# One reciprocal for the denominators of four heads and four query chunks, spread by TensorE

**Trace summary.** How to read it: one execution, slowest core, us unless ns; L and a number is a source line. 1 busy time by engine, 2 the same in 40 slices (tenths; PEclk the granted TensorE clock), 3 DMA queues, 4 the chain that set the end, 5 groups by cost and what they waited for, 6 DMA issues and landing times.

```text
span 1765.7 us, 34177 instructions
## 1 busy us (share of the span) xinstructions
PE 1517.6 (86%) x11577; PEld 661.3 (37%) x11577; DVE 1249.1 (71%) x3199; ACT 1036.4 (59%) x2258; POOL 808.5 (46%) x728
## 2 busy tenths in 40 slices
PE   2685798999889988999899998999899998889876
PEld 1352453245333543345333542345333533232221
DVE  5564579667886789668986789667976778577532
ACT  2372474667557765677557755677567765736532
POOL 5156346434645456354734556354734461513142
PEclk9996699999999999999999999999999999989875
DMA  6752451136212532136212622145212620201010
GB/s 232 239 151 63 140 162 41 49 104 173 67 46 61 157 110 65 46 107 164 71 37 74 184 75 60 52 120 148 71 34 85 186 77 7 61 13 37 1 36 7
DMA packets 139646, 159.38 MB, mean 90 GB/s; under 512 B 16256, under 2 KB 101072, under 8 KB 138576
## 3 DMA queue, kind: packets, MB, share of 16 engines
q1 hardware_dynamic: 135376, 148.79, 28.9%
q0 software_dynamic: 4096, 8.40, 1.7%
HBM read 115.96 MB, written 40.85 MB: 89 GB/s over the span
## 4 chain that ended last, share of the span: by engine, by line
PE 54%; DVE 19%; issue 9%; ACT 7%; POOL 5%; DMA 3%; SPq 3%; POOLq 0%; DVEq 0%; ACTq 0%
PE banks L438 52%; DVE negmax L839 8%; ACT probs L1188 2%; ACT hm L1257 2%; POOL h_lo L1442 1%; DVE pack L846 1%; DVE xs L1007 1%; DVE h L1072 1%; PE banks L695 1%; POOL xslots L1376 1%; DVE h L1067 1%; DMA qkc<-relm 1%; DVE scr L835 1%; DMA xslots<-kp 1%; DMA wt<-wexp 1%
## 5 line engine op out<-in xcount | busy, mean ns | idle before, releaser
L1188 ACT ACTIVATE probs<-banks 128x512 f32<-128x512 f32 (+3 forms) x1216 | 580.9, 534 | 383.5 <-PE banks L438 374.5
L839 DVE TENSOR_REDUCE negmax<-banks 128x1 f16<-128x512 f32 x768 | 492.7, 685 | 127.5 <-PE banks L438 122.6
L835 DVE CUSTOM_DVE_ANT_0 scr<-banks,mask_row 128x384 bf16<-128x384 f32 (+3 forms) x512 | 230.0, 486 | 163.9 <-PE banks L438 161.4
L438 PE MATMUL banks<-kp,qs 32*128 32x512 f16 (+3 forms) x1024 | 243.9, 359 | 64.5 <-DMA kp<-relk 26.7
L438 PE MATMUL banks<-probs,vp 128*32 128x512 f32 (+3 forms) x2048 | 241.5, 545 | 1.4 <-POOL probs L1354 1.4
L438 PE MATMUL banks<-qs,kp 32*128 32x512 f16 (+3 forms) x1024 | 215.4, 351 | 20.2 <-ACT probs L1188 15.3
L1382 POOL TENSOR_TENSOR hl<-hm,hh 128x512 f16<-128x512 f32 x120 | 139.1, 1159 | 153.6 <-DVE hh L1002 153.6
L1402 POOL TENSOR_TENSOR psums<-psums,probs 128x1024 f32<-128x1024 f32 x64 | 149.1, 2354 | 110.5 <-PE banks L438 110.5
L1257 ACT ACTIVATE hm<-banks,wt 128x128 f32<-128x128 f32 x480 | 137.5, 374 | 85.7 <-PE banks L438 84.9
L1442 POOL TENSOR_TENSOR h_lo<-h,h_hi 128x512 f16<-128x512 f32 x96 | 111.9, 1187 | 155.5 <-DVE h_hi L1080 105.5
L438 PE MATMUL banks<-qkc 97*128 97x512 f16 (+1 forms) x512 | 169.0, 401 | 12.9 <-DMA qkc<-pack 4.3
(11 more groups left out here) (209 smaller groups left out, 2463.9 us busy)
## 6 DMA issues: line engine op xcount, KB each, us to landing
wt<-wexp SPq DMA_DIRECT2D x120, 258.0 KB, 3.0
wt<-wexp SPq DMA_DIRECT2D x120, 256.0 KB, 3.0
qkc<-relm SPq DMA_DIRECT2D x96, 128.0 KB, 3.2
qs<-relq SPq DMA_DIRECT2D x64, 128.0 KB, 2.7
kp<-relk SPq DMA_DIRECT2D x64, 128.0 KB, 2.9
relm<-halves SPq DMA_DIRECT2D x32, 256.0 KB, 2.1
xg<-xslots SPq DMA_DIRECT2D x24, 256.0 KB, 2.9
yslots<-yv SPq DMA_DIRECT2D x24, 256.0 KB, 3.6
```

The lines of the kernel that those rows point to most:

```text
L438: return nc.tensor.matmul(psum[rows_, bank, cols_], lhsT, rhs, start=start, stop=stop)
L835: v.tensor_tensor_reduce(scr[:, s, 0:kw], psum[:, SCO + s, 0:kw], mask_row[:, T - kw:T], -1.0, 3e38, ALU.add, ALU.min, negmax[:, g.n % 2, ...
L839: v.tensor_reduce(negmax[:, g.n % 2, c, h:h + 1], psum[:, SCO + s, 0:kw], AX.X, ALU.max, negate=True).then_inc(sem("max"), 1)
L1188: a.activation(keys(g, c)[:, 2 * pair + s, q0:T], psum[:, TRA + s, q0:T], ACT.Exp, scale=SCALE[main(g)]).then_inc(sem("exp"), 1)
```

**Timings so far.**

| | before |
|---|---|
| time, median of 3 runs | 1766.61 us (1764.49 to 1771.63) |
| profiled execution: its time, span | 1767.44 us, 1765.7 us |
| TensorE matmul busy | 1517.6 us, 86% |
| VectorE busy | 1249.1 us, 71% |
| ScalarE busy | 1036.4 us, 59% |
| GpSimd busy | 808.5 us, 46% |
| mean granted TensorE clock | 0.943 |
| chain that ended last, by engine | TensorE 54%, VectorE 19%, issue 9%, ScalarE 7%, GpSimd 5% |
| VectorE's wait for TensorE ahead of row maxima (both kinds) | 161.4 + 122.6 us |
| TensorE's weight loads waiting for row maxima (both kinds) | 172.8 + 57.2 us |

**Reference program.**

```python
def _mha(xq, xkv, Win, bi, Wout, bout, nh):            # nh = 4, hd = 32
    q = (xq @ Win[:, :h] + bi[:h]).reshape(b, sq, nh, hd).transpose(0, 2, 1, 3)
    k = (xkv @ Win[:, h:2 * h] + bi[h:2 * h]).reshape(b, sk, nh, hd).transpose(0, 2, 1, 3)
    v = (xkv @ Win[:, 2 * h:] + bi[2 * h:]).reshape(b, sk, nh, hd).transpose(0, 2, 1, 3)
    probs = jax.nn.softmax(einsum('bhqd,bhkd->bhqk', q, k) / sqrt(hd), axis=-1)
    ctx = jnp.einsum('bhqk,bhkd->bhqd', probs, v)
    return ctx.transpose(0, 2, 1, 3).reshape(b, sq, h) @ Wout + bout
...
causal_ctx = _mha(hidden_states, hidden_states, ca_Win, ...)
ctx = ctx * (1.0 - CAUSAL_W) + causal_ctx * CAUSAL_W
meta_ctx = _mha(ctx, ctx, mc_Win, ...)
ctx = ctx * (1.0 - META_W) + meta_ctx * META_W
return ctx @ Wo + bo
```

**Change tried.** The denominator matmuls use a band of ones, `band`, so that chunk `tc` of 128 queries lands in rows 8*tc to 8*tc+7 of each head's 32 rows: the result is one tile of 128 rows by 128 columns instead of 512. VectorE inverts that tile with one instruction into `rf`. A new TensorE step, `ca_wide` and `mc_wide`, picks one row of `rf` for each head and chunk with a column of the identity, broadcast to 32 columns, and writes 512 columns to bank N again. VectorE multiplies `oc` by that bank, in place of GpSimd's product with `r_b`. Two waits that guarded `r_b` go, and the new step joins the order of bank N. With a start 80 slots apart, `ca_wide` (140) and `ca_mul` (141) of one batch stand beside `k0` (-19, so slot 141) of the batch two later, which uses the same bank.

```diff
-      "ca_div": 136, "ca_mul": 141,
+      "ca_div": 136, "ca_wide": 140, "ca_mul": 141,
...
-      "mc_div": 249, "mc_mul": 250, "mc_o": 254,
+      "mc_div": 249, "mc_wide": 250, "mc_mul": 251, "mc_o": 254,
...
-N_USES = [..., "caq", "cak"]
+N_USES = [..., "caq", "cak", "ca_wide", "mc_wide"]
...
                         own("n", "den", g.n)
-                        for part_ in (keys(g, c), psums):
+                        for part_, tc in [(part_, tc) for part_ in (keys(g, c), psums) for tc in range(NC)]:
                             for h in range(GH):
-                                last = mm(N, slice(0, T), ones[:, :], part_[:, h, :], part_ is not psums, part_ is psums,
+                                last = mm(N, slice(0, P), band[:, 24 - 8 * tc:56 - 8 * tc], part_[:, h, ch(tc)],
+                                          part_ is not psums and tc == 0, part_ is psums and tc == NC - 1,
                                           rows_=slice(32 * h, 32 * h + 32))
...
                 def mixing(G):                                  # TensorE
                     for name in ("ca", "mc"):
+                        if (b := due(G, f"{name}_wide")) is not None:
+                            taken(pe, "n", "den", MAIN[name, b, 0].n)
+                            own("n", f"{name}_wide", b)
+                            for tc in range(NC):
+                                for h in range(MH):
+                                    row = C("ident")[:, 32 * h + 8 * tc:32 * h + 8 * tc + 1].broadcast_to([P, 32])
+                                    last = mm(N, ch(tc), row, rf[:, :], True, True, rows_=slice(32 * h, 32 * h + 32))
+                            last.then_inc(sem("n_full"), 1)
                         if (b := due(G, f"{name}_o")) is not None:
-                            pe.wait_ge(sem("oc"), OCS[f"{name}_mul", b] + 1)
+                            taken(pe, "n", f"{name}_wide", b)
...
                     if (b := due(G, "k0r_out")) is not None:    # VectorE
-                        if b >= 2:
-                            dve.wait_ge(sem("oc"), OCS["ca_mul", b - 2] + 1)
                         turned(b, "k0r", r_b, "sin")
...
                 def mixing(G):                                  # VectorE
                     for kind in ("ca", "mc"):
-                        for k in range(NC):
-                            if (b := due(G - k, f"{kind}_div")) is not None:
-                                g = MAIN[kind, b, 0]
-                                if k == 0:
-                                    full(dve, "n", "den", g.n)
-                                    if kind == "ca" and b + 2 < B:
-                                        dve.wait_ge(sem("rope"), ROPES["q0_sum", b + 2] + 1)
-                                ins = v.reciprocal(r_b[:, ch(k)], psum[:, N, ch(k)])
-                                if k == NC - 1:
-                                    ins.then_inc(sem("n_taken"), 1)
+                        if (b := due(G, f"{kind}_div")) is not None:
+                            full(dve, "n", "den", MAIN[kind, b, 0].n)
+                            v.reciprocal(rf[:, :], psum[:, N, 0:P]).then_inc(sem("n_taken"), 1)
+                        if (b := due(G, f"{kind}_mul")) is not None:
+                            full(dve, "n", f"{kind}_wide", b)
+                            dve.wait_ge(sem("out_taken"), MAIN[kind, b, 0].n + 1)
+                            v.tensor_tensor(out=oc[:, :], in0=oc[:, :], in1=psum[:, N, :], op=ALU.mult).then_inc(sem("n_taken"), 1)
...
-                def mixing(G):                                  # GpSimd
-                    for kind in ("ca", "mc"):
-                        if (b := due(G, f"{kind}_mul")) is not None:
-                            g = MAIN[kind, b, 0]
-                            taken(pool, "n", "den", g.n)
-                            pool.wait_ge(sem("out_taken"), g.n + 1)
-                            p_.tensor_tensor(out=oc[:, :], in0=oc[:, :], in1=r_b[:, :], op=ALU.mult).then_inc(sem("oc"), 1)
```

More of the change, by code:

```diff
@@ L124 @@
       "caq_out": 78, "caq_low": 79, "caq_send": 80, "cak": 79, "cak_out": 79, "cak_low": 82, "cak_send": 82,
-      "ca_spread": 109, "cav": 112, "cav_out": 113, "v1": 129, "v1_out": 130, "bo": 100, "ca_div": 136, "ca_mul": 141,
+      "ca_spread": 109, "cav": 112, "cav_out": 113, "v1": 129, "v1_out": 130, "bo": 100, "ca_div": 136, "ca_wide": 140, "ca_mul": 141,
       "ca_o": 142, "ca_o_out": 144, "gelu1": 151, "gelu2": 166, "f3": 171, "f3_out": 173, "f3_add": 172, "back1": 181,
       "ctx": 181, "mcq": 205, "mcq_out": 205, "mcq_low": 207, "mcq_send": 209, "mck": 207, "mck_out": 208, "mck_low": 209,
-      "mck_send": 212, "mc_spread": 217, "mcv": 220, "mcv_out": 221, "mc_div": 249, "mc_mul": 250, "mc_o": 254,
+      "mck_send": 212, "mc_spread": 217, "mcv": 220, "mcv_out": 221, "mc_div": 249, "mc_wide": 250, "mc_mul": 251, "mc_o": 254,
       "mc_o_out": 255, "ctx2": 256, "wo1": 257, "wo1_out": 257, "store": 258}
@@ L208 @@
           + ["xT0", "lat", "v1"])
-N_USES = ["k0", "k0r", "pos"] + [("y", q) for q in range(NC)] + ["q0", "q0r", "xT1", "cg", "q1", "k1", "caq", "cak"]
+N_USES = ["k0", "k0r", "pos"] + [("y", q) for q in range(NC)] + ["q0", "q0r", "xT1", "cg", "q1", "k1", "caq", "cak", "ca_wide", "mc_wide"]
 SPLITS = [("q0_sum", "q0", 0, 32), ("k0_sum", "k0", 1, 32), ("q1_out", "q1", 0, 32), ("k1_out", "k1", 1, 32),
@@ L215 @@
 XNS = numbered(["x_norm", "x1_norm"])
-OCS = numbered(["ca_mul", "mc_mul"])
 ROPES = numbered(["q0_sum", "k0_sum"])
@@ L286, in build @@
         mask_row = sb("mask_row", [P, T], BF16)
-        ones = sb("ones", [P, 32])
+        band = sb("band", [P, 56])
+        rf = sb("rf", [P, P])
         neghalf = sb("neghalf", [P, NC])
@@ L1137, in set_up @@
                     nc.vector.tensor_scalar(mod_bias[:, :], r_b[:, 0:1], 0.5, None, ALU.mult).then_inc(sem("s_set"), 1)
-                nc.vector.memset(ones[:, :], 1.0)
+                nc.vector.memset(band[:, 0:24], 0.0)
+                nc.vector.memset(band[:, 24:32], 1.0)
+                nc.vector.memset(band[:, 32:56], 0.0)
                 nc.vector.memset(ones16[:, :], 1.0)
@@ L1482, in _ @@
                     ffn(G)
-                    mixing(G)
             @block.sync
```

**Predicted.** VectorE was taken to bound stretches with causal groups, TensorE those with meta groups. Saving 10 us in causal groups and 1.5 at the end, less 6 in meta groups, gave about 5 us saved: 1761 us, range 1744 to 1776.

**Outcome.** The edit cost 0.82% of the run time.

| | before | after |
|---|---|---|
| time, median of 16 runs each | 1766.21 us (1762.58 to 1772.93) | 1781.73 us (1770.18 to 1792.89) |
| ratio, 95% interval | | 1.0082 [1.0061, 1.0103] |
| profiled execution: time, span | 1767.44, 1765.7 us | 1788.6, 1786.9 us |
| TensorE matmul busy, instructions | 1517.6 us, 11577 | 1545.3 us, 12857 |
| VectorE busy | 1249.1 us | 1217.2 us |

The account below looks back on a forecast made before the run.

Parts of the forecast that it names:

- 12 us for the wait: Slot 141, six of eight causal groups: TensorE stalls about 2 us because the shared bank's product queues behind VectorE's score reductions.
- eight causal groups at 2.85: Causal groups: 2.85 us leave saturated VectorE; after the stall, six groups save 0.8 us each and two save 2.8.
- the end at 1.5: Program end, first reciprocal to projection: 4.78 us shrink to 0.95 + 1.1 to 2.0 + 0.69, plus slower denominators; 1.5 saved.
- 6 for the meta groups: Meta groups, paced by TensorE: it gains 1.3 us of work, about 0.4 comes back; 7 times 0.9 lost.
- the 0.68 us product: Each of 16 groups: a product added to VectorE, 0.68 us, estimated from its other 512-column operations.
- TensorE's spreading in the causal groups: 16 float32 matmuls of 128 columns added to TensorE in each group, about 0.9 to 1.2 us.
- Splitting the denominators' matmuls in four: Denominator matmuls on TensorE, each group: splitting them in four adds 0.2 to 0.4 us.
- The strongest way to the other side: Stall eats the whole causal gain, all 16 groups pay TensorE's 1.3 us: 1785 us; slower overall was given 0.17.

**Why the prediction was wrong.**

The main cause of the slowdown is a wait that the change puts into the order of a shared PSUM bank. VectorE's new product is queued behind the row maxima of slot 141, and TensorE's key projection of a later batch needs the bank in the same slot. TensorE is idle 2.06 us, six times, and the granted clock falls to 0.50 (1.2 GHz) behind five of these waits. With the spreading (TensorE's new step) and the product moved two slots earlier, and nothing else, the kernel took 1755.97 us, a ratio of 0.9951 against 1.0082 as changed: the wait and what follows it are 0.0131 of 1766, 23 us (18 to 29 by the intervals). With the same wait and one VectorE operation of 0.68 us ahead of it put into the kernel before, six times, and no matmul added, it took 1792.57 us (ratio 1.0149). Cause and effect are shown both ways.

The forecast was 1761 us, and 1781.73 was measured. Two terms of its sum make up the 21 us: it had 12 us for the wait, which cost 23, and its other terms come to 18 us saved (eight causal groups at 2.85, the end at 1.5, less 6 for the meta groups), where the kernel without the wait saved 0.49% of 1764, 8.6 us.

Point by point:

- **VectorE sets the pace in the stretch with a causal group, so 2.85 us of reciprocals count in full.** This step failed. VectorE was busy 33.12 of 35 us there, but a queue with hardly a gap is not yet the thing that everything waits for. With three of four reciprocals left out of the kernel before and all else kept, the slot of the key projection came 1.44 us earlier after the output copy in a group that ran at 2.4 GHz, and no earlier in two where the clock had dipped ahead of it; over all 16 groups 18.5 of 45 us came back. The sum also put TensorE's spreading in the causal groups at nothing, and left out the 0.68 us product that it names as added to VectorE. In the one changed group of five with full clock there, slot 140 had its last scores 0.68 us earlier after the output copy (13.08 against 13.76 us), the spreading in it took more than that, and slot 141 began 0.20 us later (16.36 against 16.16). With the spreading and the product two slots earlier, the distance from a causal group's output copy to the meta group's was no shorter than before (89.4 against 89.2 us in the mean of five, 88.8 as the shortest of both). So the causal groups had nothing left against the wait, where 0.8 us each was forecast.
- **TensorE stalls about 2 us in six of eight groups.** Right in place, number and size: 2.06 us, six times. But the rows that it was read from were those of the slot behind: the scores at 501.22 us belong to slot 142, those of slot 141 start at 499.29 us. The delay that stays in the time is 2.5 to 2.7 us, read where the clock did not fall.
- **The clock was left out of the sum.** This is the other failed step. The stretch behind the wait ran at 1.2 GHz after five of the six, and where it did, it cost 3.2 us beside the delay (75.7 against 72.5 us from the key projection to the meta group's output copy). With six matmuls that nobody reads placed in the wait these stretches went and the kernel took 1771.98 us against 1781.73 as changed. By their ratios, 1.0043 and 1.0082, this is 7 us, with 1 to 13 allowed by the intervals; about 16 us of the 23 are the delay, six times 2.7.
- **The meta groups lose 0.9 us each.** Not so. With the spreading and the product two slots earlier, the distance from a meta group's output copy to the next causal group's changed by -1.9 to +0.8 us, and by -0.3 us in the mean of five, from one profile each. Relief and added work cancel there.
- **The end gets 1.5 us shorter.** About right: 4.78 us from the first reciprocal to the projection became 2.99, 1.8 us less.
- **Splitting the denominators' matmuls in four costs 0.2 to 0.4 us.** It cost nothing that the trace shows: the first half took 0.87 us from start to start with 32 instructions (487.17 to 488.04 us) and 0.86 us with eight (1749.80 to 1750.66 us). The Trainium skill, "TensorEngine Tiling (Array Packing)", section Instruction Overhead, puts about 60 cycles of overhead on each matmul; no such cost shows in these times, and the measurement decides.

The strongest way to the other side in the forecast was 1785 us: the stall eats the whole causal gain and all groups pay 1.3 us. Its first half is what happened, and the 1.2 GHz stretches came on top; the second did not, as the meta groups lost nothing that shows.

The Trainium skill, "TensorE: Matmul & The Clock Gate", Part 1, says that the array gets half of its clock pulses unless TensorE has been busy of late, and that the monitor's phase is not tied to the kernel's start. The trace agrees with the first: 0.50 behind an idle stretch, 1.00 behind a filled one. The second fits a slow stretch behind five waits and none behind the sixth, and the 22.7 us between the fastest and the slowest of 16 runs, where the kernel before had 10.4 (and 16.1 in another set of 19 runs); no run here sets the phase, so it is not shown.

**What to carry to other kernels.**

When a job goes into the fixed order of a shared bank, look for the next user of that bank and count the slots between the job's release and that use: the release here sat near the end of VectorE's slot and the use at the start of TensorE's same slot. Two slots of distance turned 0.8% slower into 0.5% faster. Price a busy engine's relief by taking the work away alone; here the engine was busy 95% of the stretch, and under half of what left it came back as time.

**What the runs showed of the hardware that was not expected.**

A pause of 2.06 us of TensorE was followed by a lower clock in five of six places: in the stretch from 507.9 to 514.5 us it was 0.50, and a 512-column float16 matmul took 0.61 us in place of 0.39. The price of such a stretch, 3.2 us, was more than the 2.5 to 2.7 us of the wait that led to it. With six matmuls whose output nobody reads placed in the pause, the clock was 1.00 behind it in all six places, and the program was 7 us shorter by the ratios (1 to 13 us). Short stretches at 0.50 also stand where no such wait is, as at 879.3 us in the kernel before, and in the two groups where only the kernel without three of four reciprocals had one, nothing of that kernel's gain was to be seen.
